# Graph layers and LSTM on Trainium2: the first group of graphs in two halves, and another order of products in the first chunk

**Profiler page.** One profiled execution on the slowest core, in us unless ns is written; L12 is line 12 of the kernel. 1 busy time (PEld: TensorE's weight loads), 2 busy tenths in 40 slices (PEclk: granted clock), 3 DMA queues, 4 the chain that ended last, 5 costly groups with the idle time before them and its releaser, 6 DMA issues.

```text
span 492.3 us, 6860 instructions
## 1 busy us (share of the span) xinstructions
PE 440.1 (89%) x2401; PEld 374.2 (76%) x2401; DVE 368.6 (75%) x690; ACT 296.7 (60%) x469; POOL 94.5 (19%) x224
## 2 busy tenths in 40 slices
PE   2589998975699999999899999999999999989984
PEld 1567874434699998998788888899998887867763
DVE  6888877888286766546999887786878859677674
ACT  1467758814546454638999786767665745555342
POOL 3999400003563728100000000000000000000000
PEclk9999998996699999999999999999999999999997
DMA  8900000000000000000000000000001010111102
GB/s 261 285 1 0 0 1 1 0 0 0 1 0 1 1 1 1 1 0 1 1 1 0 1 1 0 2 1 0 1 0 37 8 44 15 29 30 55 44 22 64
DMA packets 17289, 11.25 MB, mean 23 GB/s; under 512 B 575, under 2 KB 17134, under 8 KB 17262
## 3 DMA queue, kind: packets, MB, share of 16 engines
q1 hardware_dynamic: 17180, 10.88, 7.6%
q10 hardware_dynamic: 82, 0.02, 0.0%
HBM read 6.71 MB, written 4.19 MB: 22 GB/s over the span
## 4 chain that ended last, share of the span: by engine, by line
PE 66%; DVE 19%; POOL 6%; ACT 6%; issue 3%; DMA 1%; ACTq 0%; DVEq 0%; POOLq 0%
PE ps L397 18%; PE ps L399 17%; PE ps L398 17%; PE ps L477 6%; ACT gate L764 3%; DVE gate L1042 2%; POOL lnt L352 2%; PE ps L535 2%; PE ps L536 2%; PE ps L537 2%; POOL normed L365 1%; DVE x_row L1089 1%; PE ps L488 1%; DVE gate L1116 1%; DVE gate L1122 1%
## 5 line engine op out<-in xcount | busy, mean ns | idle before, releaser
L764 ACT ACTIVATE gate<-ps,lbias 128x512 f32<-128x512 f32 (+2 forms) x252 | 147.7, 658 | 79.9 <-PE ps L399 73.8
L397 PE MATMUL ps<-h_hi,wl_hi 128*128 128x512 f32 (+2 forms) x252 | 94.8, 376 | 5.4 <-DVE x_row L1089 3.8
L398 PE MATMUL ps<-h_lo,wl_hi 128*128 128x512 f32 (+2 forms) x252 | 93.0, 369 | 0.0
L399 PE MATMUL ps<-h_hi,wl_lo 128*128 128x512 f32 (+2 forms) x252 | 92.8, 368 | 0.0
L1116 DVE TENSOR_TENSOR gate<-gate 128x512 f32<-128x512 f32 (+2 forms) x36 | 22.0, 612 | 50.5 <-ACT gate L764 50.5
L397 PEld LDWEIGHTS ps<-h_hi,wl_hi 128*128 128x128 f32 x252 | 47.6, 189 | 15.1 <-issue 5.9
L397 PE MATMUL ps<-mid_hi,wl_hi 128*128 128x512 f32 (+2 forms) x144 | 51.9, 361 | 1.6 <-DVE mid_lo L1062 1.6
L399 PEld LDWEIGHTS ps<-h_hi,wl_lo 128*128 128x128 f32 x252 | 47.6, 189 | 7.0
L398 PEld LDWEIGHTS ps<-h_lo,wl_hi 128*128 128x128 f32 x252 | 47.6, 189 | 6.1
L398 PE MATMUL ps<-mid_lo,wl_hi 128*128 128x512 f32 (+2 forms) x144 | 51.6, 358 | 0.0
L399 PE MATMUL ps<-mid_hi,wl_lo 128*128 128x512 f32 (+2 forms) x144 | 51.5, 358 | 0.0
(11 more groups left out here) (160 smaller groups left out, 957.4 us busy)
## 6 DMA issues: line engine op xcount, KB each, us to landing
out_dram<-x_row SPq DMA_DIRECT2D x16, 256.0 KB, 2.3
x_row<-in_x_dram SPq DMA_DIRECT2D x3, 1024.0 KB, 11.9
x_row<-in_x_dram SPq DMA_DIRECT2D x2, 512.0 KB, 5.5
raw_l<-in_L_gnn_Wih_dram SPq DMA_DIRECT2D x4, 256.0 KB, 5.9
raw_l<-in_L_gnn_Whh_dram SPq DMA_DIRECT2D x3, 256.0 KB, 4.8
raw_a<-in_adj_dram SPq DMA_DIRECT2D x1, 256.0 KB, 2.8
raw<-in_L_gnn_W_dram SPq DMA_DIRECT2D x2, 128.0 KB, 7.4
raw_g<-in_L_gnn_Wg_dram SPq DMA_DIRECT2D x2, 64.0 KB, 6.0
```

The lines of the kernel that those rows point to most:

```text
L397: pe.matmul(dst, w_hi, m_hi, start=start, stop=False, skip_group_check=True)
L398: pe.matmul(dst, w_hi, m_lo, start=False, stop=False, skip_group_check=True)
L399: return pe.matmul(dst, w_lo, m_hi, start=False, stop=stop, skip_group_check=True)
L764: act.activation(gate[:, u % SLOTS, f, 0:cols], ps[:, 4 * (u % 2) + f, 0:cols], ACT.Tanh if f == 2 else ACT.Sigmoid, bias=lbias[:, col:col ...
```

**Old kernel.**

- time, median of 3: 492.48 us
- the profiled execution: its time: 494.08 us
- the profiled execution: its span: 492.3 us
- TensorE (PE) busy: 440.1 us, 89%
- VectorE (DVE) busy: 368.6 us, 75%
- ScalarE (ACT) busy: 296.7 us, 60%
- GpSimd (POOL) busy: 94.5 us, 19%
- PE tenths of slices 9 to 12 of 40 (12.3 us each, counted from 1): 7 5 6 9
- clock that TensorE was granted in the same slices, tenths: 9 6 6 9
- chain that ended last, by engine: PE 66%, DVE 19%, POOL 6%, ACT 6%, issue 3%, DMA 1%
- POOL normalise, 128x128 (L365), mean of one: 453 ns
- ACT normalise, 128x128 (L635, two forms), mean of one: 483 ns
- DVE tail of one group, 128x1024 (L794), mean of one: 1238 ns

**Computes.**

```python
h = relu(layernorm(x))
agg = einsum('nm,bmd->bnd', A_hat, h)            # A_hat: adj + I, scaled by node degrees
z = relu(batchnorm(agg @ W1.T + b1))             # 128 -> 256 features, mean over all 8192 rows
x = x + batchnorm(z @ W2.T + b2)                 # 256 -> 128
h = relu(layernorm(x))
h = relu(einsum('ts,bsh->bth', adj, h @ Wg0 + bg0))
h = relu(einsum('ts,bsh->bth', adj, h @ Wg1 + bg1))
for p in 1, 2, 3, 4:                             # windows of p nodes, one LSTM each
    last = lstm_last(Wih[p-1], Whh[p-1], ..., windows(h, p))
    h = h.at[:, last node of each window].set(last)
x = x + h
```

**Patch.** The last group's product of the second layer finishes one PSUM bank and then the other; VectorE takes the statistics straight from PSUM, and ScalarE copies the bank pair out afterwards. The batch norm's shift takes one instruction instead of two. The first group's batch norm, transposes, addition, statistics, normalising, head, tail and aggregation go in two halves of two graphs, with mean and variance by `bn_aggr` on VectorE in place of GpSimd's arithmetic. The first chunk's products are issued in another order, with group 1 of chunk 0 aggregated after the first weights of group 0, and group 0 of chunk 1 aggregated before the last product of chunk 0. The loops over chunks on TensorE and VectorE are written out. The LSTM's second unit uses banks 1, 4 and 5.

```diff
+
+        def bank_of(u, f):
+
+            return {0: 1, 2: 4, 3: 5}[f] if u == 1 else 4 * (u % 2) + f
...
-            for g in range(NG):
+            for h in range(2):
+                v, less_mean = (half_rows(lnt[:, 0, t, :], h) for t in (4, 5))
+                root_, shift_ = half_rows(rstd[:, 0, :], h), half_rows(shift[:, 0, :], h)
+                minus_half = powers[:, 0:TT * HB].rearrange("p (t b) -> p t b", b=HB)
+                pool.wait_ge(st_ready, len(LOADS) + h + 1)
+                link(pool.tensor_tensor(root_, v, minus_half, ALU.pow))
+                pool.tensor_tensor(shift_, less_mean, root_, ALU.mult).then_inc(stat_ready, 1)
+                pool.wait_ge(stat_ready, len(LOADS) + h + 1)
+                pool.wait_ge(y_ready, 2)
+                for b in range(h * HB, (h + 1) * HB):
+                    last = pool.tensor_scalar(normed2[:, 0, 0, b, :], x_row[:, b, 0, :],
+                                              rstd[:, 0, b:b + 1], shift[:, 0, b:b + 1], ALU.mult, ALU.add)
+                last.then_inc(n_ready, 1)
+            for g in range(1, NG):
                 k = g % 2
-                layernorm_stats(len(LOADS) + g, lnst[:, k, :, :], [lnt[:, k, t, :] for t in range(6)], rstd[:, k, :], shift[:, k, :])
-                normalise(normed2, NG + g, g, rstd[:, k, :], shift[:, k, :])
+                layernorm_stats(len(LOADS) + g + 1, lnst[:, k, :, :], [lnt[:, k, t, :] for t in range(6)], rstd[:, k, :], shift[:, k, :])
+                normalise(normed2, NG + g + 1, g, rstd[:, k, :], shift[:, k, :])
...
+            def aggregate(k, a_hi, a_lo, done, graphs=range(GB)):
+
+                for b in graphs:
...
+            second_product(CHUNKS - 1, 0)
+            pe.wait_ge(z2_sb, NG)
+            pe.wait_ge(hid_ready, HH * NG)
+            for c in range(2):
+                for hh in range(HH):
+                    last = pe.matmul(ps[:, 6 + c, :], w2_t[:, hh, :], z1[:, hh, NG - 1, c * BANK:(c + 1) * BANK],
+                                     start=hh == 0, stop=hh == HH - 1, skip_group_check=True)
+                last.then_inc(z2_ps, 1)
...
+            for h in range(2):
+                pe.wait_ge(y_ready, h + 1)
+                for t in range(TT):
+                    for b in range(HB):
+                        first = (h * HB + b) * N + t
+                        last = pe.transpose(ps[:, 4 + h, (t * HB + b) * D:(t * HB + b + 1) * D],
+                                            y_col[:, 0, first:first + N - t:TT], ident[:, :])
+                last.then_inc(y_ps, 1)
+            pe.wait_ge(y_ready, 3)
+            pe.wait_ge(z2_sb, 2 + NG)
+            rows_again(1, 6)
+            pe.wait_ge(y_ready, 4)
+            pe.wait_ge(x1_ready, 2)
+            rows_again(0, 4)
+            pe.wait_ge(wl_done, NMAT)
+            pe.wait_ge(n_tail, NG + 1)
+            aggregate(0, adj_hi, adj_lo, agg2_ps, range(0, HB))
+            pe.wait_ge(y_ready, 5)
+            pe.wait_ge(x1_ready, 3)
+            rows_again(1, 6)
+            pe.wait_ge(n_tail, NG + 2)
+            aggregate(0, adj_hi, adj_lo, agg2_ps, range(HB, GB))
+
+
+
...
+            def rows_ahead(i, k):
+
+                pe.wait_ge(y_ready, 2 * i + 5 + k + 1)
+                pe.wait_ge(h_tail, 2 * i + k + 1)
+                pe.wait_ge(x1_ready, 2 * i + 4 + k)
+                rows_again(k, 4 + 2 * k)
...
+            def graph_layers(i, rows_too, aggregated):
+
+                if not aggregated:
+                    aggregate_rows(i, 0)
+                if rows_too:
+                    rows_ahead(i, 0)
+                aggregate_rows(i, 1)
+                first_weights(i, 0)
+                if rows_too:
+                    rows_ahead(i, 1)
+                first_weights(i, 1)
                 for k in range(2):
-                    pe.wait_ge(n_tail, NG + 2 * i + k + 1)
-                    aggregate(k, adj_hi, adj_lo, agg2_ps)
-                    if k == 0:
-                        rows_ahead(0)
...
-
+                    second_aggregate(i, k)
+
+            first_weights(0, 0)
+            rows_ahead(0, 0)
+            aggregate_rows(0, 1)
+            second_weights(0, 0, True)
+            first_weights(0, 1)
+            rows_ahead(0, 1)
+            second_aggregate(0, 0)
+            second_weights(0, 1, True)
+            aggregate_rows(1, 0)
+            second_aggregate(0, 1)
+            for i in range(1, CHUNKS):
+                graph_layers(i, i < CHUNKS - 2, i == 1)
...
                 x_hi, x_lo = (seq(t, c, w, s, first, count) for t in (h_hi, h_lo))
                 if w == 1:
 
-                    pe.wait_ge(h_tail, 2 + (2 * c + 2 if u == 0 else NG))
+                    pe.wait_ge(h_tail, 2 + (2 * c + 2 if u < 2 else NG))
+                    if u == 1:
+                        pe.wait_ge(h_tail, 2 + NG - 1)
                 elif s == 0:
                     pe.wait_ge(h_done, chain_done(c, n))
...
+            act.wait_ge(last_stats, 2)
+            act.activation(z2[:, NG - 1, :], both(6), ACT.Copy).then_inc(z2_sb, 1)
             act.wait_ge(bn2_ready, 1)
 
...
-            for i in range(2):
-                for k in range(2):
-                    batchnormed(i, k)
+                        next_rows(i + 1, k)
+                    layers_head(i, k)
+
+            for h in range(2):
+                cols = slice(h * BANK, (h + 1) * BANK)
+                act.activation(y_col[:, 0, cols], z2[:, 0, cols], ACT.Identity,
+                               bias=sh_a[:, 2:3], scale=sc_a[:, 2:3]).then_inc(y_ready, 1)
+            batchnormed(0, 1)
+            for n in range(5, NMAT):
+                lstm_head(n, ps[:, n % 4, :])
             for k in range(2):
-                normalise_2(0, k, act_tiles(k))
-                rows_head(normed2, NG + k, k)
-            for k in range(2):
-                batchnormed(2, k)
-            for i in range(CHUNKS):
-                graph_layers(i, i + 1 < CHUNKS, i + 3 < CHUNKS)
-
-
-            def tanh_c(c, n):
-                w, s, first, count = STEPS[n]
-                u, cols = UNIT[c, n], count * CB
-                act.wait_ge(c_ready, u + 1)
-                act.activation(gate[:, u % SLOTS, 2, 0:cols], cell_of(c, n), ACT.Tanh).then_inc(tc_ready, 1)
+                batchnormed(1, k)
+            for h in range(2):
+                act.wait_ge(stat_ready, len(LOADS) + h + 1)
+                for b in range(h * HB, (h + 1) * HB):
+                    m = GB + b
+                    last = act.activation(normed2[:, 0, 1, b, :], x_row[:, b, 1, :], ACT.Identity,
+                                          bias=shift[:, 0, m:m + 1], scale=rstd[:, 0, m:m + 1])
+                last.then_inc(n_act, 1)
+                act.wait_ge(n_act, NG + h + 1)
+                act.wait_ge(n_ready, NG + h + 1)
+                act.activation(s_hi[:, 0, :].rearrange("p (t b d) -> p t b d", t=TT, b=GB)[:, :, h * HB:(h + 1) * HB, :],
+                               half_tiles(normed2[:, 0, :, :, :], h), ACT.Relu).then_inc(n_head, 1)
+            batchnormed(2, 0)
+            aggregated_head(0, 0)
+            normalise_2(0, 1, act_tiles(1))
+            rows_head(normed2, NG + 2, 1)
+            batchnormed(2, 1)
+            first_weights_head(0, 0)
+            batchnormed(3, 0)
+            aggregated_head(0, 1)
+            second_weights_head(0, 0)
+            first_weights_head(0, 1)
+            batchnormed(3, 1)
+            normalise_2(1, 0, act_tiles(2))
+            next_rows(1, 0)
+            layers_head(0, 0)
+            second_weights_head(0, 1)
+            aggregated_head(1, 0)
+            normalise_2(1, 1, act_tiles(2))
+            next_rows(1, 1)
+            layers_head(0, 1)
+            for i in range(1, CHUNKS):
+                graph_layers(i, i + 1 < CHUNKS, i + 3 < CHUNKS, i == 1)
+
 
...
+                if width == 1:
+                    dve.scalar_tensor_tensor(out=shift_, in0=d, scalar=scale, in1=beta, op0=ALU.mult,
+                                             op1=ALU.add).then_inc(done, 1)
+                else:
+                    link(dve.tensor_tensor(d, d, scale, ALU.mult))
...
+                                 z2[:, 2 * i + k, c * BANK:(c + 1) * BANK]).then_inc(step, 1)
+
+            with dve.Fori(0, CHUNKS - 1) as i:
+                second_out(i, 0)
+                lstm_tail(i, ps[:, i, :])
+                second_out(i, 1)
+            second_out(CHUNKS - 1, 0)
+            lstm_tail(CHUNKS - 1, ps[:, CHUNKS - 1, :])
+            for c in range(2):
+                dve.wait_ge(z2_ps, NG + c)
+                dve.bn_stats(st2[:, 2 * NG - 2 + c, :], ps[:, 6 + c, :]).then_inc(last_stats, 1)
+            links["value"] = links["value"] + NG * 2 - 2
             dve.wait_ge(step, links["value"])
+            dve.wait_ge(last_stats, 2)
             batchnorm_affine(2, [st2[:, :, :]], HH, 1, (R_B2, R_G2, R_BE2), bn2_ready)
...
+            def first_half_group(h):
+
+                dve.wait_ge(y_ps, h + 1)
```

(194 more changed lines are left out.)

153 lines of the change are left out of this document (64 added, 89 removed).

**Outcome.** Change in run time: -1.1%.

The changed kernel takes 489.18 us (median of 5; 487.31 to 489.20) against 492.48 us (median of 5; 492.25 to 493.95). The ratio on record is 0.9892 with a 95% interval of 0.9867 to 0.9918, which is 1.1% faster. It isn't the ratio of these two medians, which is 0.9933: the kernel before took 493.84 us in the mean of 29 later runs, and against that the mean of the five changed runs, 488.77 us, stands at 0.9897. The profiled execution took 488.97 us, with a span of 487.1 us against 492.3.

The account below looks back on a forecast made before the run. The prediction took a serial chain of 19.4 us before the first aggregation as the bound. Of 7.7 us taken off it, about 5.3 us would arrive after new TensorE waits, giving 487.3 us, range 485.0 to 490.0.

Parts of the forecast that it names:

- a gain as the likely case: Whole kernel: faster by over 0.3% was given 0.88, within 0.3% 0.07, slower 0.05.
- The serial chain of 19.4 us: From the second layer's last product, about 106.8 us, to the first aggregation at 126.17 us, engines hand over one to another.
- 7.7 us come off the chain: Copy, halved steps and GpSimd arithmetic leave the chain before the first half aggregation, which then starts near 118.4 us.
- Group 1 is aggregated near 131 us instead of 133.6: In chunk 0, group 1's aggregation comes earlier, with group 0's first weights and one group of transposes, 2.9 us, already done.
- the sum is 5.3 us: Total gain from group 1's earlier aggregation and the 2.9 us of work done ahead of it, about 5.3 us.
- After the half aggregations TensorE waits 2 to 3 us: After group 0's two half aggregations TensorE waits for head and tail, about 2 to 3 us, as other work shares VectorE.
- The rest of the chunk stays dense: The reordered rest of the chunk should leave TensorE without gaps; it was full there, VectorE busy 19.3 of 26.4 us.
- The new order could let the clock stay low: Strongest way to slower: first-chunk waits for VectorE's late tails keep the clock low; 2 us more waits give 494.5 us.
- The second unit's new banks bring almost nothing: At the LSTM's start ScalarE is busy all 20.0 us, so the new banks bring almost nothing.

**Why the prediction came out right, and which of its reasons were wrong.**

The main cause of the gain is not the division into halves. It is that the steps ahead of the aggregations of chunk 0's two groups became shorter, so that group 1, the later of the two, is aggregated 4.3 us sooner (22.70 against 26.98 us after the last product of the second layer), and TensorE, nearly full from there on, carries that to the LSTM's first gate (4.64 us sooner). A kernel with the first group undivided and the products in their old order, which keeps the shorter steps and the new place of a batch-norm pass of ScalarE (y_col), took 488.93 us, at 0.9894 of the time before, where the full change had 0.9892; its first gate came 4.20 us sooner than before. Halves and new order together are worth the other 0.44 us, and neither showed a gain without the other. With the halves in the old order the gate came 1.40 us later than with the whole group in the old order: TensorE then waited 4.19 us ahead of group 1's aggregation and its clock fell. With the new order and the group whole it came 5.52 us later. (In both of these, ScalarE and VectorE also write the head and tail of the first aggregation ahead of group 1's, which the kernel with neither does the other way round; how much that place alone is worth was not tried.)

The forecast's steps are given shortened, not word for word.

- The forecast of 487.3 us, 485.0 to 490.0, with a gain as the likely case: the measured 489.18 us is inside and the direction right. The forecast gain was 5.2 us, the profiled spans differ by 5.2 us and the medians by 3.3 us. That it came so near is in part luck, as the wrong step below shows.
- "The serial chain of 19.4 us from the last product to the first aggregation bounds the kernel here": right only for the part that group 1 waits for too. With the copy out of PSUM put back ahead of the statistics, the first gate came 1.67 us later, against the 1.24 us and some 0.2 us that the forecast gave it. For the steps of the first group alone it doesn't hold, as the next point shows.
- "7.7 us come off the chain to the first aggregation": right in size, 8.17 us. But this was the wrong chain to follow. Putting the group in one piece, with the old order, made the first aggregation 4.6 us later and the first gate only 0.44 us later. After group 0 the engines have to do group 1, and GpSimd begins that arithmetic no sooner with the halves (14.09 us after the last product) than without (13.55 us).
- "Group 1 is aggregated near 131 us instead of 133.6, but first weights and a group of transposes, 2.9 us, are done by then; the sum is 5.3 us" (its two parts add up to 5.5): the step that failed. Group 1 came at 129.28 us, sooner than said, and the work ahead of it gave almost nothing. With the old order of products and TensorE kept busy by 30 idle transposes in its wait, the first gate was only 0.28 us later than with the new order. The transposes were no gain at all, for the old order can do them in the same wait; the 1.9 us of first weights were paid back by a new wait of 1.50 us at 152.9 us and 0.36 us at 129.3 us. The two errors, group 1 too late by 1.7 us and 2.9 us ahead that were 0.3, went opposite ways, so that at the gate only 0.7 us of the 5.3 were missing; this is the luck in the number.
- "After the half aggregations TensorE waits 2 to 3 us for head and tail": 2.37 us, right. "The rest of the chunk stays dense": wrong by those 1.50 us. The wait has a plain reason: the second aggregation of a group reads the buffer into which the next chunk's head for that group goes. That head (1.06 us) and tail (1.24 us) can start only once it has ended; in the old order the other group's aggregation of 3.1 us and a group of transposes lie between, in the new one only the transposes, 1.12 us.
- "The new order could let the clock stay low and end at 494.5 us": the new order did the reverse. With the halves and the old order TensorE idled 4.19 us ahead of group 1, its clock fell from 1.00 to 0.50, that is from 2.4 to 1.2 GHz, and 24 products took 4.64 us instead of 3.13; that kernel took 491.33 us. Where the clock was low in the changed kernel, it cost nothing: with TensorE kept busy and the clock at 1.00 the first gate moved by 0.08 us.
- "The second unit's new banks bring almost nothing": from first gate to end the changed kernel takes 266.2 us against 266.7, and ScalarE is busy 20.0 of 20.0 us at that place in both. All six experiments kept the banks and took 266.1 to 266.4 us. The banks were not tried alone, so how much of the 0.5 us is theirs stays open.

How the 4.2 us come about is read from the traces; by a run of its own only the copy was isolated. The first y_col pass starts 3.05 us after the last product against 4.95 (statistics straight from PSUM, one instruction less); y_col and transposes together take 0.8 us less, for the first transposes still found the clock at 1.00, where before it was 0.50 (112 to 118 us); `bn_aggr` and two small instructions bring GpSimd's power 1.0 us after the statistics instead of 1.8; that makes 3.4 us, by which GpSimd begins group 1's arithmetic sooner. The rest, near 1 us, is not a shorter step but the place of a y_col pass, that of the next chunk's first group: before, it stood behind the head of group 1, and its transposes held group 1's aggregation back from 132.67 to 133.65 us.

**What to carry to other kernels.**

Where two groups go through the same engines one after the other and the stage behind them is full, the group that comes last sets the gain: shorten what both share, and follow the second group's chain before dividing the first. Bringing work forward on a full engine pays only until the buffer that it frees or needs comes up again; look for the wait that it makes a stage later. A wait of 4.2 us on TensorE cost 1.5 us more in the products behind it, so such a wait is worth filling, even with work that nobody reads, if the products behind it are on the chain; where they weren't, 42 idle transposes moved the end of the stage by 0.08 us.

**What the runs showed of the hardware that was not expected.**

- TensorE's clock fell from 1.00 to 0.50 late in or just behind waits of over 4 us in these traces (108.2 to 112.9 us before; 123.7 to 127.9 us with the old order), and inside the dense transposes that followed a wait of 2.55 us in the changed kernel. The low stretch at 78 to 80 us is there in five of the eight profiles and absent in three. Products of 256 columns started 0.213 us apart at 0.50 and 0.12 us apart at 1.00. The Trainium skill's page "TensorE: Matmul & The Clock Gate" (Wait — 56ns, not 53.3ns?) gives the distance in the low state as columns over 1.2 GHz, which is 0.213 us here and agrees. For the high state it gives columns over 2.4 GHz and some 2.5 ns; that makes an estimate of 0.109 us for 256 columns, where the trace has 0.12 us, and the trace decides. The same page (What's actually happening) says that the number of slow products differs from run to run of one kernel; that the low stretch comes and goes between profiles agrees with it.
- GpSimd's small instructions stood still while VectorE read two operands from SBUF. A TENSOR_SCALAR on 128x8, 0.20 us otherwise, took 1.28 us (119.66 to 120.94 us) with VectorE's tail s_lo<-normed,s_hi running from 119.65 to 120.88 us; before the change one took 1.19 us the same way, and with a tail of half the size in the changed kernel one took 0.65 us. The Trainium skill's page "SBUF — State Buffer" (Who interferes with whom) has this rule: a VectorE instruction with two inputs in SBUF contends with a GpSimd instruction that reads SBUF, because its second input comes through a read interface that the two engines share. The trace agrees in all these cases: each time GpSimd's instruction ended within 0.1 us of the end of VectorE's. The delay lies on group 1's chain.
- GpSimd's power costs by the element: 0.55 us for one per partition, 1.02 for four, 1.67 for eight. Mean and variance of eight tiles by `bn_aggr` on VectorE took 0.64 us in all.
